# Normalisation of finished output chunks inside the last chunk, fillers tied to the search, and comparisons on GpSimd, in a delta-rule attention and sparse feed-forward kernel

### Which function is being tuned?

```python
def step(St, inp):                       # scanned over 512 tokens, for each of 16 heads; State is 128x128
    kt, qt, vt, at, bt = inp
    Sk = jnp.einsum('bhij,bhj->bhi', St, kt)
    err = Sk - vt
    Sn = at[..., None] * St - (bt[..., None] * err)[..., None] * kt[:, :, None, :]
    ot = jnp.einsum('bhij,bhj->bhi', Sn, qt)
    return (Sn, ot)
...
mu = out.mean(-1, keepdims=True)
var = out.var(-1, keepdims=True)
o = (out - mu) * jax.lax.rsqrt(var + 1e-05) * ln_g + ln_b
g = jax.nn.sigmoid(x @ Wg.T).reshape(Bb, Ss, H, DV)
o = (o * g).reshape(Bb, Ss, H * DV)
return o @ Wo.T
...
scale = jnp.mean(jnp.abs(W))             # ternary_quant, for W_syn and W_out
q = jnp.clip(jnp.round(W / (scale + 1e-08)), -1.0, 1.0) * scale
return W + jax.lax.stop_gradient(q - W)
...
z = x_flat @ ternary_quant(W_syn).T + b_syn
k = max(1, int(N * (1.0 - TARGET_SPARSITY)))          # 102 of 1024
topv, _ = jax.lax.top_k(z, k)
thresh = topv[:, -1:]
hidden = jnp.where(z >= thresh, jax.nn.relu(z), 0.0)
out = hidden @ ternary_quant(W_out).T + b_out
return layernorm(x + out, gamma, beta)
...
x = _layernorm(x + _L0_attn_ref(x, ...), axis=-1)
x = _layernorm(x + _L0_ffn_ref(x, ...), axis=-1)
```

### Which lines change?

In the last chunk the centring starts a leaf earlier (leaves 2 to 4). The variances of the three finished chunks move into leaf 5, the scales of the first two into leaves 6 and 7, with their inverse roots and diagonals on VectorE; the rest of these chunks' work is placed between VectorE's last additions of the fourth chunk. The 40 fillers behind the first feed-forward product become 3, then 2 behind every second step of the search. Both comparisons of a weight piece move from VectorE to GpSimd, ahead of its three passes. In output chunks but the last, GpSimd's fourth state decay waits for VectorE's last `wn` of the chunk. The gate is loaded with a semaphore of its own.

```diff
-            if last and 3 <= l < 2 + OUT_CHUNKS:
+            if last and 2 <= l < 1 + OUT_CHUNKS:
...
-                pe.wait_ge(sig["out"], o)
-                norms["centre"](pe, l - 3)
+                pe.wait_ge(sig["out"], l - 1)
+                norms["centre"](pe, l - 2)
+            if last and l == 5:
+                norms["variances"](pe)
+            if last and l >= 6:
+                norms["scales"](pe, l - 6)
...
-                if last and 4 <= l < 3 + OUT_CHUNKS:
-                    norms["squares"](act, l - 4)
+                if last and 2 <= l < 1 + OUT_CHUNKS:
+                    norms["squares"](act, l - 2)
+                if last and l in (4, 5):
+                    norms["roots"](act, l - 4)
...
-        def compared(k, l):
-
-            i, w = k // PIECES, piece[k % 4][:, :]
...
-                nc.vector.tensor_scalar(tern[0][:, :], w, thr[:, 1, i:i + 1], thr[:, 0, i:i + 1], ALU.is_gt, ALU.mult).then_inc(sig["tern"], 1)
-            else:
-                nc.vector.tensor_scalar(tern[1][:, :], w, thr[:, 2, i:i + 1], thr[:, 0, i:i + 1], ALU.is_lt, ALU.mult).then_inc(sig["tern"], 1)
...
-                if 0 <= c - TERNARY < 2 * PIECES and l in (4, 6):
-                    compared(c - TERNARY, l)
+                if c + 1 == CHUNKS and l == 5:
+                    norms["inverted"](dve)
+                    norms["diagonal"](dve, 0)
+                if c + 1 == CHUNKS and l == 6:
+                    norms["scaled"](dve, 0)
+                    norms["diagonal"](dve, 1)
-        for r in range(LATE, LEAVES):
-            late(CHUNKS - 1, r)
+        late(CHUNKS - 1, LATE)
+        norms["scaled"](dve, 1)
+        norms["diagonal"](dve, 2)
+        late(CHUNKS - 1, LATE + 1)
+        norms["gated"](dve, 0)
+        late(CHUNKS - 1, LATE + 2)
...
+            nc.gpsimd.tensor_scalar(up, w, thr[:, 1, i:i + 1], thr[:, 0, i:i + 1], ALU.is_gt, ALU.mult).then_inc(sig["tern"], 1)
+            nc.gpsimd.tensor_scalar(down, w, thr[:, 2, i:i + 1], thr[:, 0, i:i + 1], ALU.is_lt, ALU.mult).then_inc(sig["tern"], 1)
             pool.wait_ge(sig["tern"], 5 * k + 2)
             nc.gpsimd.tensor_tensor(up, up, down, ALU.subtract).then_inc(sig["tern"], 1)
             pool.wait_ge(sig["tern"], 5 * k + 3)
...
+                if has_out(c) and l == LEAVES - 1 and not last:
+                    pool.wait_ge(sig["wn"], (LEAVES - 1) * c + LEAVES - 1)
                 if c >= 1 and not last:
                     if has_out(c):
                         which = {4: (0,), 5: (1,), 6: (2,), 7: (3,)}.get(l, ())
...
-    CENTRED, SCALES, VAR = (7, 4, 5, 2), (0, 1, 3, 6), 7
+    sig = signals(sem, "p3_", "norm_in gate_in loaded cent_mm sq gained var_mm sd diag rs_mm scaled gated attn x1 xt_mm xt_ev z_mm zp z_ev zr_ev xb found y1 hid ht_mm ht_ev out_mm var root step res out")
+
+
+    CENTRED, SCALES, VAR, EARLY_VAR = (7, 4, 5, 2), (5, 4, 0, 6), 7, 4
     SPARE = 4
+    FOUND = 2 * (ROUNDS_HI + ROUNDS_LO) - 2
...
+    def early_variances(pe):
+        pe.wait_ge(sig["sq"], EARLY)
+        pe.wait_ge(sig["gained"], EARLY)
+        variances(pe, range(EARLY))
+
+    def scales(pe, c):
+
+        pe.wait_ge(sig["diag"], c + 1)
+        for b in range(BLOCKS):
+            mm = nc.tensor.matmul(ps[:, SCALES[c], P * b:P * b + P], ones, squares(c)[:, P * b:P * b + P], start=True, stop=True)
+        mm.then_inc(sig["rs_mm"], 1)
+
+    def root_first(act, step):
+        if step == 0:
+            nc.scalar.activation(rs[:, OUT_CHUNKS * BLOCKS:], eps, ACT.Sqrt)
+            return
         act.wait_ge(sig["var_mm"], 1)
-        nc.scalar.activation(rs[:, 0:EARLY * BLOCKS], ps[:, VAR, 0:EARLY * BLOCKS], ACT.Sqrt, scale=1.0 / P, bias=eps).then_inc(sig["sd"], 1)
-
-    def diagonal(dve, tile, n, cols):
+        nc.scalar.activation(rs[:, 0:EARLY * BLOCKS], ps[:, EARLY_VAR, 0:EARLY * BLOCKS], ACT.Sqrt, scale=1.0 / P, bias=eps).then_inc(sig["sd"], 1)
+
...
+    def diagonal(dve, c):
+
+        nc.vector.tensor_tensor(squares(c).rearrange("p (b i) -> p b i", i=P), ident[:, :].unsqueeze(1).broadcast_to([P, BLOCKS, P]),
+                                     rs[:, BLOCKS * c:BLOCKS * c + BLOCKS].unsqueeze(2).broadcast_to([P, BLOCKS, P]), ALU.mult).then_inc(sig["diag"], 1)
+
+    def scaled(dve, c):
+        dve.wait_ge(sig["rs_mm"], c + 1)
+        dve.wait_ge(sig["gained"], c + 1)
+        nc.vector.tensor_tensor(flat(c), flat(c), ps[:, SCALES[c], :], ALU.mult).then_inc(sig["scaled"], 1)
+
+    def gated(dve, c):
+        dve.wait_ge(sig["scaled"], c + 1)
+        if c == 0:
+            dve.wait_ge(sig["gate_in"], 16)
+            dve.wait_ge(sig["norm_in"], 32)
+        tokens = slice(CHUNK * c, CHUNK * c + CHUNK)
+        nc.vector.scalar_tensor_tensor(out=og[:, :, tokens], in0=oa[:, c, :, :], scalar=lngb[:, 1:2], in1=gate[:, :, tokens],
+                                            op0=ALU.add, op1=ALU.mult).then_inc(sig["gated"], 1)
...
+        sp.dma_start(gate[:, :, :], scratch["gate"]).then_inc(sig["gate_in"], 16)
         for dst, src in loads:
             sp.dma_start(dst, src).then_inc(sig["loaded"], 16)
...
-        def scales(c):
-
-            for b in range(BLOCKS):
-                mm = nc.tensor.matmul(ps[:, SCALES[c], P * b:P * b + P], ones, squares(c)[:, P * b:P * b + P], start=True, stop=True)
-            mm.then_inc(sig["rs_mm"], 1)
-
         def keep_busy(n, bank=SPARE):
 
             for _ in range(n):
                 nc.tensor.matmul(ps[:, bank, 0:2 * P], ident[:, :], norm[:, 0:2 * P], start=True, stop=True)
 
         values_free(pe)
-        pe.wait_ge(sig["sq"], EARLY)
-        variances(pe, range(EARLY))
-        keep_busy(4, SCALES[0])
+        scales(pe, 2)
         start(pe)
         centre(pe, EARLY)
-        pe.wait_ge(sig["diag"], 1)
-        for c in range(EARLY - 1):
-            scales(c)
-
-        pe.wait_ge(sig["sd"], 1)
         pe.wait_ge(sig["sq"], EARLY + 1)
         variances(pe, [EARLY])
-        scales(EARLY - 1)
-        pe.wait_ge(sig["diag"], 2)
-        scales(EARLY)
+        keep_busy(2)
+        scales(pe, EARLY)
         pe.wait_ge(sig["loaded"], NL)
-        pe.wait_ge(sig["gained"], EARLY)
-        keep_busy(5)
+        keep_busy(3)
         pe.wait_ge(sig["gated"], OUT_CHUNKS)
         for h in range(H):
             mm = nc.tensor.matmul(ps[:, 1, 0:HID], og[:, h, :], wo[:, h, :], start=(h == 0), stop=(h == H - 1))
@@ -1677,7 +1707,12 @@
             for k in range(KT):
                 mm = nc.tensor.matmul(ps[:, 3 + half, :], x1t[:, k, :], wsyn[:, k, cols], start=False, stop=(k == KT - 1))
         mm.then_inc(sig["z_mm"], 1)
-        keep_busy(40, SCALES[0])
+        keep_busy(3, SCALES[0])
+        for n in range(1, FOUND, 2):
+            pe.wait_ge(sig["found"], n)
+            keep_busy(2, SCALES[0])
+        pe.wait_ge(sig["found"], FOUND)
+        keep_busy(2, SCALES[0])
         nc.tensor.matmul(ps[:, 7, 0:HID], ones[0:1, :], bout[0:1, :], start=True, stop=False)
         for j in two:
             pe.wait_ge(sig["hid"], j + 1)
@@ -1693,9 +1728,6 @@
 
     def scalar(act):
 
...
-        diagonal(dve, sq[:, :, :].rearrange("p c x -> p (c x)"), 0, slice(0, EARLY * BLOCKS))
-        scaled(0)
-        scaled(1)
-        gated(0)
-        diagonal(dve, sq_last[:, :], 1, slice(EARLY * BLOCKS, OUT_CHUNKS * BLOCKS))
+        gated(dve, 1)
+        scaled(dve, 2)
+        gated(dve, 2)
+        inverted(dve, 1, slice(EARLY * BLOCKS, OUT_CHUNKS * BLOCKS))
         steps = 2
-        gated(1)
-        scaled(2)
-        scaled(3)
-        gated(2)
-        gated(3)
+        diagonal(dve, EARLY)
+        scaled(dve, EARLY)
+        gated(dve, EARLY)
+        dve.wait_ge(sig["loaded"], NL)
```

More of the change, by code:

```diff
@@ L1257, in masked @@
                     dve.wait_ge(sig["gate_out"], 16 * (GROUPS - 1) + 16)
+                    dve.wait_ge(sig["tern"], 5 * (2 * PIECES - 1) + 2)
                 if n == FIRST_OUT + 1 and s == 0:
@@ L1426, in ternary @@
         def ternary(k):
-            w = piece[k % 4][:, :]
+            i, w = k // PIECES, piece[k % 4][:, :]
             up, down = tern[0][:, :], tern[1][:, :]
+            if k == 0:
+                pool.wait_ge(sig["thr"], 3)
+            if k in (0, 4, 6):
+                number = 2 + k // 4 + k // 6
+                pool.wait_ge(sig["piece_in"][number % 2], (128, 96, 160)[number - 2])
+            if k > 0:
+                pool.wait_ge(sig["tern"], 5 * k)
+            nc.gpsimd.tensor_scalar(up, w, thr[:, 1, i:i + 1], thr[:, 0, i:i + 1], ALU.is_gt, ALU.mult).then_inc(sig["tern"], 1)
+            nc.gpsimd.tensor_scalar(down, w, thr[:, 2, i:i + 1], thr[:, 0, i:i + 1], ALU.is_lt, ALU.mult).then_inc(sig["tern"], 1)
             pool.wait_ge(sig["tern"], 5 * k + 2)
@@ L1568, in finish @@
     first = [(norm[:, :], din["norm"]), (lngb[:, :], din["lngb"])]
-    loads = [(gate[:, :, :], scratch["gate"]), (wo[:, :, :], din["woT"]), (xo[:, :], din["xo"]),
+    loads = [(wo[:, :, :], din["woT"]), (xo[:, :], din["xo"]),
```

(45 more changed lines are left out.)

### What does the profiler show before the change?

The page is one execution under the profiler, slowest core; times in us unless marked ns, Lnnn a source line. Parts: engine busy times, 40 slices in busy tenths (PEclk is TensorE's granted clock), DMA queues, the critical chain, the costliest instruction groups (busy, mean ns, idle before and its releaser), DMA issues.

```text
span 688.8 us, 16528 instructions; the slowest of 8 cores (682.7 to 688.8 us)
## 1 busy us (share of the span) xinstructions
PE 610.4 (89%) x5982; PEld 440.2 (64%) x5982; DVE 507.4 (74%) x1303; ACT 296.8 (43%) x906; POOL 389.1 (56%) x477
## 2 busy tenths in 40 slices
PE   5979898799989989999999898989998989999954
PEld 2444444567868667687786776757675757678643
DVE  3598999875757867768677787776869687743594
ACT  2886786755735344433434343333333324120101
POOL 8083946743737477685776866845574839440000
PEclk9999999989999999999999999999999999989986
DMA  8149787776175362463634523324040300450000
GB/s 254 44 112 316 206 278 236 202 220 216 37 205 145 124 215 85 147 166 109 217 109 124 177 70 123 115 71 169 2 169 2 143 33 13 140 199 1 0 0 9
DMA packets 50484, 89.64 MB, mean 130 GB/s; under 512 B 3922, under 2 KB 32083, under 8 KB 48100
## 3 DMA queue, kind: packets, MB, share of 16 engines
q1 hardware_dynamic: 50404, 88.58, 40.9%
HBM read 63.40 MB, written 24.84 MB: 128 GB/s over the span
## 4 chain that ended last, share of the span: by engine, by line
PE 48%; issue 17%; POOL 15%; DVE 13%; ACT 3%; DMA 2%; SPq 1%; POOLq 0%; DVEq 0%; ACTq 0%
PE ps L856 16%; DVE p_gp L1233 5%; PE ps L851 4%; PE ps L898 4%; PE ps L218 2%; PE ps L836 2%; POOL p_pr L405 2%; PE ps L862 2%; DVE p_top L1792 2%; DVE p_zw L1798 2%; PE ps L880 2%; PE ps L921 2%; POOL p_vr L395 2%; POOL p_wd L1408 2%; POOL p_pq L1408 2%
## 5 line engine op out<-in xcount | busy, mean ns | idle before, releaser
L1408 POOL TENSOR_TENSOR p_wd<-p_wd,p_rows 128x128 f32<-128x128 f32 (+2 forms) x95 | 107.5, 1132 | 85.1 <-DVE p_wd L1233 82.7
L856 PE MATMUL ps<-p_wd,p_gp 128*128 128x128 f32 x672 | 112.2, 288 | 0.0
L218 PE MATMUL ps<-p_xT,p_w 128*128 128x512 f32 (+1 forms) x256 | 96.4, 531 | 11.5 <-DMA p_w<-wpack 8.0
L1233 DVE TENSOR_TENSOR p_gp<-ps,keep_mn 128x256 f32<-128x256 f32 x224 | 101.7, 490 | 3.6 <-PE ps L851 3.6
L1096 ACT ACTIVATE p_rows<-ps 128x128 f32<-128x128 f32 (+1 forms) x128 | 39.5, 309 | 143.8 <-PE ps L836 143.1
L856 PEld LDWEIGHTS ps<-p_wd,p_gp 128*128 128x128 f32 x672 | 89.3, 192 | 14.7 <-issue 10.3
L305 DVE SCALAR_TENSOR_TENSOR p_y<-ps,p_cw,p_y 128x511 f32<-128x511 f32 (+2 forms) x144 | 79.4, 603 | 14.0 <-ACT p_y L248 13.7
L218 PEld LDWEIGHTS ps<-p_xT,p_w 128*128 128x128 f32 x256 | 46.7, 196 | 62.2 <-issue 54.3
L1237 DVE SCALAR_TENSOR_TENSOR p_u<-ps,keep_sc,p_ru 128x128 f32<-128x128 f32 x128 | 44.6, 349 | 42.8 <-PE ps L856 41.3
L1408 POOL TENSOR_TENSOR p_state<-p_state,p_decay 128x512 f32<-128x512 f32 x56 | 72.1, 1288 | 0.0
L1237 DVE SCALAR_TENSOR_TENSOR p_first<-ps,keep_sc,p_rows 128x128 f32<-128x128 f32 x128 | 45.5, 355 | 30.8 <-PE ps L856 24.0
(11 more groups left out here) (201 smaller groups left out, 1243.3 us busy)
## 6 DMA issues: line engine op xcount, KB each, us to landing
p_decay<-scratch_ac SPq DMA_DIRECT2D x14, 1024.0 KB, 5.4
p_w<-wpack SPq DMA_DIRECT2D x16, 512.0 KB, 11.2
p_ia<-scratch_ia SPq DMA_DIRECT2D x14, 512.0 KB, 4.1
p_ke<-scratch_ke SPq DMA_DIRECT2D x14, 512.0 KB, 4.9
p_rows<-scratch_al SPq DMA_DIRECT2D x104, 64.0 KB
scratch_ia<-p_ia SPq DMA_DIRECT2D x2, 2048.0 KB, 9.6
scratch_ke<-p_ke SPq DMA_DIRECT2D x2, 2048.0 KB, 12.0
scratch_ia<-p_ia SPq DMA_DIRECT2D x2, 1792.0 KB, 7.3
```

The source lines that it names most:

```text
L218: mm = nc.tensor.matmul(ps[:, BANK[u], 0:n], w[hg % 2][:, what, k, hh, :], xT[:, k, lo:S], start=(k == 0), stop=(k == KT - 1))
L856: return nc.tensor.matmul(out, lhsT, rhs, start=False, stop=True, skip_group_check=True)
L1233: mul = lambda o, a, b: nc.vector.tensor_tensor(o, a, b, ALU.mult)
L1408: mul = lambda o, a, b: nc.gpsimd.tensor_tensor(o, a, b, ALU.mult)
```

### What were the times without the change?

| | before |
|---|---|
| median of 3 runs | 692.28 us (692.15 to 706.71) |
| profiled execution | 690.82 us, span 688.8 us on the slowest core |
| spans of the 8 cores | 682.7 to 688.8 us |
| TensorE matmul busy | 610.4 us, 89% of the span |
| VectorE busy | 507.4 us, 74% |
| GpSimd busy | 389.1 us, 56% |
| ScalarE busy | 296.8 us, 43% |
| chain that ended last | TensorE 48%, issue 17%, GpSimd 15%, VectorE 13% |

### What was expected?

The prediction placed the effect at the turns of chunks 3 to 10 and at the end, from the last chunk on. Its terms, -1 +2 -2.5, gave about -1.5 us: 690.8 us, range 686.5 to 696.5.

### Faster or slower?

Run time went up by 2.6%.

The changed kernel took 710.05 us (median of 4 runs, 708.92 to 710.71) against 692.21 us: a ratio of 1.0258 with a 95% interval of 1.0238 to 1.0278, 17.8 us slower. The forecast was 690.8 us.

What follows compares the result with a forecast made beforehand.

Steps and rivals of the forecast that it cites:

- the stated range: Whole kernel: 686.5 to 696.5 us around the predicted 690.8 us.
- the price of a comparison on GpSimd: Turns of chunks 3 to 10: 1.3 to 1.5 us each, 2.6 to 3.0 us for both, just fitting 3.09 us idle.
- The upper bound in the same paragraph: Turns of chunks 3 to 10: each GpSimd comparison costs up to 2.1 us, having four times a 0.54 us pass's columns.
- The slower outcome that the forecast named: Chunks 3 to 10: 2.1 us comparisons overrun idle time by 1.1 us, leaves slow, about 701 us; over 2% slower 0.04.
- VectorE's relief: Turns of chunks 3 to 10: VectorE loses two passes, eight turns give back at most 1.9 us, likely 1.
- the bound: Turns of chunks 3 to 10: at most 1.9 us given back, from TensorE's 0.24 us wait.
- The early normalisation: Last chunk to the end: added work against 7.1 us removed, about 2 of it hidden; a loss of about 2 us.
- longer leaves: Last chunk, leaves 5 and 6: added products about 4.3 us; VectorE's diagonals and scaling hold the next leaf some 2 us.
- VectorE's last additions: End of the last chunk: they hold things up by 1 us more.
- the saving at the end: Ahead of the last centring: variances (3.47 us) and four fillers (3.62 us) leave, 7.1 us, about 2 hidden by VectorE's chain.
- The paced fillers: Second feed-forward product: 5.61 us to about 3.6 by a higher clock, transposes a little, 2.5 us gained together.

### Why was the prediction wrong?

The change made the kernel 17.8 us slower (ratio 1.0258, 1.0238 to 1.0278); 690.8 us, 1.5 us faster, had been forecast, and 710.05 us lies above the stated range.

**Main cause: the two comparisons on GpSimd.** With them alone moved to GpSimd the kernel was slower by a ratio of 1.0198 (1.0124 to 1.0272), and chunks 3 to 10 took 232.5 us where they took 223.3. With the whole change but the comparisons back on VectorE the ratio fell from 1.0258 to 1.0081 (1.0014 to 1.0148) and these chunks to 223.3 us. By the difference of these two, 17.8 less 5.6 us, some 12 us go with this part; the interval of the second number, 1.0 to 10.2 us, makes that rough, and by the chunks alone it is 9.4 us.

**The step that failed first: the price of a comparison on GpSimd.** The forecast took 1.3 to 1.5 us each, scaled down from a 0.54 us pass over a quarter of the columns, and found that both just fit into 3.09 us of idle time. They took 2.08 us each, 4.16 us. The upper bound in the same paragraph, four times the small pass, was 2.1 us: it was the right number. That start-up is paid once had no row of this operation behind it: GpSimd's operations on two tensors took 0.46 us over 128x128 and 1.28 us over 128x512, but the comparisons went up with the columns. The slower outcome that the forecast named, both comparisons at 2.1 us, was put at 701 us and given a chance of 0.04 to pass 2%. For chunks 3 to 10 its size came about (9.4 us against 1.1 us times eight), but by luck: the overrun was one of several terms, of both signs.

**What the price broke was not only the idle time.** GpSimd's ternary passes now run on into the first leaves of the next chunk, where VectorE has passes with both inputs in SBUF. `p_z<-p_pd,p_vr` took 0.49 us for its two before and 1.57 us beside a GpSimd pass, and `p_wd<-p_u,p_rows` went from 0.31 to 1.32 us; the two ended 0.15 and 0.14 us behind the GpSimd pass that ran beside them, and TensorE waited 0.67 us for the latter. With the comparisons on GpSimd but its third ternary pass left out, GpSimd was again idle for 1.15 us ahead of `p_pd`, its next pass that the recurrence needs, and chunks 4 to 7, in which TensorE also makes the gate's products, were still 0.80 us longer than before. There the held VectorE passes, not a late `p_pd`, are the cost. The Trainium skill, SBUF — State Buffer, "Who interferes with whom", says that a VectorE instruction with two SBUF inputs contends with a GpSimd instruction that reads SBUF, and that whoever comes first holds the shared port pair for its whole instruction; the rows of `p_z` and `p_wd` agree. In the chunks without gate products GpSimd was late as well: with the comparisons alone moved, `p_pd` was ready 1.52 us before GpSimd began on it, and TensorE waited 0.24 and 0.42 us for ScalarE's passes behind it, beside the 0.67 us for `p_wd`. What each of the two costs alone was not measured.

**VectorE's relief: missed too, on the other side.** The forecast gave back about 1 us, at most 1.9, since TensorE waited 0.24 us in chunk 4 for what stood behind the second comparison. That holds for the four chunks with gate products only. In the other four the kernel before showed a hold of a like kind, and the forecast did not use it (core 2, chunk 8):

```profile
386.31 1.81 POOL L1408 TENSOR_TENSOR p_wd<-p_wd,p_rows 128x768 f32<-128x768 f32 x1
386.79 1.62 DVE L1332 TENSOR_SCALAR w_tern<-w_piece,w_thr 128x512 f32<-128x512 f32 x1
...
388.81 0.46 PE L856 MATMUL ps<-p_first,p_gp 128*128 128x128 f32 x2 [1.32 <-DVE p_first L1237]
```

The second comparison took 1.62 us beside a GpSimd decay, where it took 0.54 us in chunk 4, begun 0.24 us before that decay's end; and TensorE waited 1.32 us. With the comparisons gone, TensorE's `p_first` products of leaves 6 and 7 started 2.04 us apart in these chunks, not 3.24. From leaf 4 to the next chunk's leaf 0 the relief was 1.2 us a chunk without gate products and 0.3 us with them, some 6 us for the eight, three times the bound. So the turns cost more than the chunks show: from leaf 0 to leaf 2 of the next chunk 1.2 us more behind a chunk with gate products and 1.7 us more behind one without, at a granted clock of 1.00.

**Where the rest of the longer chunks is.** At a granted clock of 1.00 the changed chunks took about 29.24 us with gate products (28.27 before) and 28.08 to 28.3 us without (27.55 before), some 6.5 us for the eight. The other 2.9 of 9.4 us are 14 of the 64 chunks on the eight cores, which took 29.6 to 32.0 us at a granted clock of 0.89 to 0.94 (on core 2, chunks 5 and 6 took 30.78 us each at 0.94, on core 0 chunk 4 took 32.01 us at 0.89); the other 50 had 1.00. Before, no core's total for the eight chunks left 223.27 to 223.34 us. On core 6 the drop came behind a turn, the passage from one chunk to the next, in which TensorE waited: it was busy 1.34 of the 3.0 us from 405 to 408, and from 409 to 412 the clock was 0.50. On core 0, at the same turn, it was busy 1.69 of 3.0 us and the clock stayed at 1.00. Which wait sets a drop off was not found.

**The early normalisation: the sign was right, the size was not.** A loss of about 2 us was forecast: 6.3 us of longer leaves and 1 us of VectorE's last additions, against 7.1 us removed from the end, of which 2 were hidden. Moved alone it cost a ratio of 1.0120 (1.0021 to 1.0220), 6.6 us by the stretch from chunk 15 on. The term that failed most is the saving at the end. From leaf 7's `p_first` product to the projection 4.1 us were to be won; it was 0.9 us (17.5 us against 18.4, medians of the cores; 17.3 with the move alone). On every core TensorE waited 1.9 us for VectorE's last outputs ahead of the last centring, so that the centring came only 1.7 us sooner (7.29 us behind that product, not 8.95). From there to the projection it then took 10.2 us where it took 9.3, on core 2 at a granted clock of 0.50 to 0.60; before, the clock was back at 1.00 some 2 us into this stretch.

The leaves grew by 7.5 us, not 6.3: 2.7 from leaf 5 to 6, 3.9 from 6 to 7, and 1.0 from 2 to 3, where four of the cores waited 1.0 to 1.4 us for the load of the normalisation's constants. Two of their terms were as said or near: 24 variance products, 2.84 to 3.3 us, inside leaf 5, and VectorE's diagonals and scaling that hold up two leaves, for which TensorE waited 0.82 and 1.43 us with the move alone. Left out was the clock: in the changed kernel it left full speed during the variance products (0.85), with the move alone behind them (1.00, then 0.73), and in both leaf 6 ran at 0.50, its eight `p_wd` products in 1.92 us instead of 1.06. In the kernel before the clock fell at the same products too (0.58 from 616 to 618 us, then 0.50 to 622), but there the recurrence was over; the move took the drop into it.

**The paced fillers: right.** 2.5 us were forecast; from the start of the projection to the end it took 56.0 us instead of 58.2, 2.2 us less, in the changed kernel and with the fillers alone tied to the search. The second feed-forward product went from 5.61 to 3.73 us and the transposes ahead of it from 1.97 to 1.09 us. The times alone (ratio 0.9976, 0.9932 to 1.0019) can't tell this from nothing.

**The sum.** On the median core 9.4 us (chunks 3 to 10) and 5.0 us (chunk 15 on) make 14.4 us. The slowest core sets the time: 11.1 and 5.7 us, and 2.7 us late at chunk 3, less 1.2 us in chunks 11 to 14, make its 18.3 us of span. Its 5.7 us are 8.6 us of longer leaves, less 0.8 us up to the projection and 2.2 us behind it. GpSimd's new wait in output chunks changed nothing that the trace shows: chunks 11 to 14 took 138.6 us against 138.7.

### What carries over to other kernels?

Before work goes to GpSimd, price it by the nearest row of the same operation scaled by the whole number of columns, and then look not only at GpSimd's idle time but at which two-input SBUF passes of VectorE will run beside it: here they lasted as long as the GpSimd pass. Read a wait in every kind of chunk and not in one: 0.24 us in chunk 4 was 1.32 us in half of the chunks. Work put into a recurrence's leaf costs its own time, the waits of every engine that serves it in order, and the clock that it leaves behind, and where it stood it saves only what no other engine's chain hides: of 7.1 us taken away here, 0.9 us came back. Where a product follows a long search on another engine, a few fillers tied to the search's steps can keep the clock for it: 1.00 here instead of 0.61.

### What was not expected of the hardware?

- A GpSimd comparison and multiplication by two per-partition scalars over 128x512 float32 took 2.08 us, with one tensor read; a GpSimd operation on two tensors of that size took 1.27 us.
- The granted clock fell without an idle stretch of TensorE in the trace: in the changed kernel, during the 24 variance products, 3.20 us back to back, its mean was 0.85, and behind them 0.50.
